# Attention on one core: the first 1024 keys of each softmax sum taken by ScalarE from the maximum products, the rest as before, and the maxima one step further ahead

## The chip, the core and the metric

The kernel runs on one core of a Trainium2 chip. Its engines are TensorE (PE in the profile; PEld is its weight load), VectorE (DVE), ScalarE (ACT), GpSimd (POOL) and SyncE (SP), which issues most transfers. Each engine works through its own list of instructions in order, and semaphores tie the lists together. The metric is the device time of one execution in microseconds. Three runs of the kernel before took 4637.46, 4641.28 and 4643.66 us; the median is 4641.28. The profiled execution took 4642.48 us, and its span from the first to the last instruction is 4640.8 us.

## The reference

One transformer layer over 4096 tokens of width 512, all in float32. Its attention has 16 query heads of 32 values and one shared key and value head:

```python
h = _layernorm(x, axis=-1) * (1 + ca) + sa
qkv = h @ w_attn                      # 16 query heads, one key head, one value head, 32 wide
q, k = rotated(q), rotated(k)         # rotary positions
attn = softmax(q @ k.T * 32 ** -0.5)  # 16 heads x 4096 queries x 4096 keys
x = x + ga * ((attn @ v) @ w_out)
h = _layernorm(x, axis=-1) * (1 + cb) + sb
x = x + gb * (sum over each token's 4 of 16 experts + shared expert)(h)
```

## The kernel before

Four phases follow each other: a projection phase, the attention phase (from about 290 to 3780 us of the span), a phase with the shared expert and the routing, and a phase with the 16 experts. The change lies in the attention phase alone.

The attention phase works in 128 units, one for each of 8 blocks of 512 queries and each of 16 heads. Block 0 and block 7 are written out; blocks 1 to 6 are one loop over blocks with 16 units in its body. Every four heads (a turn, TURNS = 4 in a block) share one set of output buffers. For each unit the kernel needs, for 512 queries against 4096 keys:

- **Scores with keys on partitions.** 32 matmuls (`score`, L669) of 128 keys by 512 queries into a ring of three PSUM banks (`ps_s`, RING = 3). The operands carry two extra rows that subtract the query's maximum. ACT takes the exponential of each (L648) into `probs`: 16 buffers of 128 x 1024, one for a pair of score tiles.
- **Maxima with queries on partitions.** The maximum is needed before the unit's scores, so the same products are made once more, seven steps ahead (LEAD = 7), with queries on partitions: 32 matmuls (`max_product`, L662), eight chunks of 512 keys for each of four tiles of 128 queries, into four banks (`ps_max`). DVE reduces every chunk to its maximum (L753), and four small reductions (`split_maxima`) turn a unit's maxima into the two rows that are placed with the queries by a transfer.
- **Weighted values.** `weigh_group` (L677): 8 matmuls for every four steps add the values, weighed with `probs`, into `ps_acc`.
- **The softmax sum.** POOL adds the pairs 0 to 10 of a unit to one 128 x 1024 buffer (`pool_sum`, L600, ten additions; POOL_PAIRS = 11). `add_weights` (L690) then adds over the keys with a matrix of ones on PE: the ten halves of the pairs 11 to 15 and the two halves of `pool_sum`, 12 matmuls, in step 5 of the next unit (SUM_VISIT = 5). The result takes a place in the ring of score banks, and ACT copies it out (`copy_sums`).

A unit has 16 steps. In a step PE issues score, maximum product, score, maximum product. In the steps 1, 5, 9 and 13 (VISIT = 1, modulo GP = 4) it also issues `weigh_group`; the steps between are called a group of eight pairs below. In the units 2 to 5 of the blocks 1 to 7 step 3 also holds one tile of the output projection of the block before (`project_tile`, L696).

What orders the work: a score waits until the exponential three places earlier is done. The maximum product into a bank waits until DVE has reduced the chunk four places earlier. ACT rewrites a `probs` buffer once PE and POOL have read it in the unit before. `add_weights` waits for POOL's tenth addition. Once in a turn DVE merges the four partial results (`merge_acc`), adds and inverts the sums (`invert`), and multiplies (`scale`, L783); MERGES holds the steps of the next turn in which it does so.

Of the kernel before, what the change touches and what calls it, by code (L numbers as in the profile page):

```python
# [14 lines left out]
P = 128  # L15
# [28 lines left out]
LEAD = 7  # L44
# [7 lines left out]
SUM_VISIT = 5  # L52
SUM_AT = 2 * (SUM_VISIT + 1)
O_STEP = 3
POOL_PAIRS = 11
# [3 lines left out]
MERGES = {(0, 5): (0, 1), (0, 9): (2,), (1, 5): (3,)}  # L59
# [367 lines left out]
def attention_phase(nc, sem, kept, x, w_out, x2, q_parts, inv_rows, k_ext, v_ext, xg, out, sw_gate, sw_up, w_in, win_loaded):  # L427


    with ExitStack() as ctx:  # L430
# [5 lines left out]
        chunk_max = [sb(f"chunk_max{n}", [P, TPB, CHUNKS]) for n in range(2)]  # L436
        neg_pair = sb("neg_pair", [P, TPB, 2])
# [5 lines left out]
        acc_parts = sb("acc_parts", [P, 4, BLK])  # L443
        sum_parts = sb("sum_parts", [P, 4, BLK // HD])
# [22 lines left out]
        inv_stored, inv_spread = sem("inv_stored"), sem("inv_spread")  # L467
        o_done, x2_ready, vstep = sem("o_done"), sem("x2_ready"), sem("vstep2")
# [22 lines left out]
        def tail_sum_event():  # L491
            return UNITS * EVENTS - 1

# [18 lines left out]
        def _(sp):  # L512
# [35 lines left out]
            def finish(u, v, n, copied_sums):  # L548

                sp.wait_ge(acc_copied, u + 1)  # L550
                move(acc_copy[n], acc_parts, v, HD, acc_moved[n])
                sp.wait_ge(exp_done, copied_sums)
                move(sum_copy[n], sum_parts, v, 1, sum_moved[n])

            def unit(b, s, first, last):
                u, v, n = b * H + s, s % HPI, s % 2
                if not first:
# [4 lines left out]
                    finish(u - 1, before, 1 - n, sum_event(u - 1) + 1)  # L562
                if not (last and s == H - 1):
                    place_maxima(u + 1, (v + 1) % HPI, 1 - n)
                if last and s <= KC:
                    load_shared(s)
                if v == 0 and not (isinstance(u, int) and u == 0):
                    spread_inverses(b * TURNS + s // HPI)
# [10 lines left out]
            place_maxima(0, 0, 0)  # L579
            sp.dma_start(x_in[:, :, :], x_tiles[:, 0:TPB, :]).then_inc(xin_loaded, 16)  # L580
# [3 lines left out]
            finish(UNITS - 1, HPI - 1, (UNITS - 1) % 2, tail_sum_event() + 1)  # L584
# [7 lines left out]
        def _(pool):  # L592
            def unit(b, s, first, last):
                u, n = b * H + s, s % 2
                for i in range(1, POOL_PAIRS):
                    pool.wait_ge(exp_done, event(u, 2 * i + 1, first) + 1)
                    if i >= 2:
                        pool.wait_ge(pool_step, u * (POOL_PAIRS - 1) + i - 1)
                    before = probs[0] if i == 1 else pool_sum[n]
# [910 lines left out]
```

## Time and profile before

| | value |
|---|---|
| median of three runs | 4641.28 us |
| profiled execution | 4642.48 us |
| its span | 4640.8 us |
| PE busy | 4498.4 us, 97% |
| DVE busy | 3152.5 us, 68% |
| ACT busy | 2392.8 us, 52% |
| POOL busy | 3393.1 us, 73% |
| mean granted TensorE clock | 0.985 |

Busy time is the time in which an engine has an instruction in work, over the whole span. It is an average over four phases, so what bounds the attention phase is read from stretches inside that phase, from the timeline of a unit, and from the waits. The matmuls of one engine are pipelined: the intervals between their starts tell their cost, not their durations.

### The profile page before, as it was taken

To read this page: it belongs to the slowest core of one execution; us is meant where nothing else is said; L and a number is where in the kernel's file an instruction comes from. 1 tells how busy PE (TensorE), PEld (TensorE's weight loads), DVE (VectorE), ACT (ScalarE), POOL (GpSimd) and SP (SyncE) were. 2 spreads that over 40 slices of the span, in tenths; PEclk is the share of its full clock that TensorE was granted. 3 is DMA by queue.
4 is the path that set the end of the run, shared out by engine and by line. 5 is a ranking of instruction groups with operands and counts; after the bars stand their busy time and mean duration, and the time that the engine had idled before them with its cause. 6 is when DMAs were issued, how large, how long until landed. Compare 5 with 4: busy or idle time off the path is not lost. (4 is left out here: it accounts for less than half of the span.)

```text
span 4640.8 us, 78782 instructions
## 1 busy us (share of the span) xinstructions
PE 4498.4 (97%) x23224; PEld 2727.0 (59%) x23224; DVE 3152.5 (68%) x5553; ACT 2392.8 (52%) x4812; POOL 3393.1 (73%) x1730
## 2 busy tenths in 40 slices
PE   6879999999999999999999999999999979999998
PEld 4546666666566566665666666566666635444566
DVE  4468887788778878877887788778878832522222
ACT  1326666666566666665666566566656643100111
POOL 1329999899889888988998899889988940188011
PEclk9979999999999999999999999999999989999999
DMA  4221111010010001100100010011111022142464
GB/s 154 78 89 42 40 44 31 20 40 22 21 38 22 23 20 39 25 21 20 38 24 21 20 40 22 21 38 24 26 39 43 19 64 67 57 138 78 146 194 102
DMA packets 198973, 232.92 MB, mean 50 GB/s; under 512 B 101181, under 2 KB 101181, under 8 KB 198016
## 3 DMA queue, kind: packets, MB, share of 16 engines
q1 hardware_dynamic: 172880, 186.19, 13.8%
q0 software_dynamic: 14848, 17.12, 1.7%
q10 hardware_dynamic: 10800, 24.25, 1.5%
q8 instruction: 210, 3.44, 0.3%
q14 instruction: 235, 1.93, 0.1%
HBM read 132.17 MB, written 86.07 MB: 47 GB/s over the span
## 5 line engine op out<-in xcount | busy, mean ns | idle before, releaser
L600 POOL TENSOR_TENSOR pool_sum<-pool_sum,probs 128x1024 f32<-128x1024 f32 x1152 | 2754.4, 2391 | 243.1 <-ACT probs L648 150.7
L753 DVE TENSOR_REDUCE chunk_max<-ps_max 128x1 f32<-128x512 f32 x4096 | 2509.7, 682 | 576.1 <-PE ps_max L662 574.8
L648 ACT ACTIVATE probs<-ps_s 128x512 f32<-128x512 f32 x4096 | 2066.8, 624 | 604.6 <-PE ps_s L669 604.3
L669 PE MATMUL ps_s<-q_ext,k_ext 98*128 98x512 f32 x4096 | 1707.4, 417 | 16.9 <-issue 15.5
L662 PE MATMUL ps_max<-k_ext,q_ext 96*128 96x512 f32 x4096 | 1650.2, 405 | 14.4 <-DVE chunk_max L753 9.5
L662 PEld LDWEIGHTS ps_max<-k_ext,q_ext 96*128 96x128 f32 x4096 | 1267.8, 310 | 169.6 <-DVE chunk_max L753 28.4
L669 PEld LDWEIGHTS ps_s<-q_ext,k_ext 98*128 98x128 f32 x4096 | 778.0, 190 | 472.6 <-issue 449.2
L677 PE MATMUL ps_acc<-probs,v_ext 128*32 128x512 f32 x8192 | 988.2, 600 | 1.0 <-ACT probs L648 1.0
L677 PEld LDWEIGHTS ps_acc<-probs,v_ext 128*32 128x32 f32 x8192 | 214.1, 109 | 439.5 <-issue 438.2
L600 POOL TENSOR_TENSOR pool_sum<-probs 128x1024 f32<-128x1024 f32 x128 | 304.0, 2375 | 180.2 <-ACT probs L648 180.0
L690 PE MATMUL ps_s<-probs,v_ext 128*32 128x512 f32 x2560 | 351.3, 592 | 1.0 <-POOL pool_sum L600 1.0
L625 ACT ACTIVATE sum_copy<-ps_s 128x512 f32<-128x512 f32 x128 | 76.5, 597 | 497.9 <-PE ps_s L690 470.6
L1015 POOL TENSOR_SCALAR send<-x_ring,inv 128x512 f32<-128x512 f32 x32 | 67.8, 2119 | 240.7 <-DVE slot_of L1246 239.5
L690 PEld LDWEIGHTS ps_s<-probs,v_ext 128*32 128x32 f32 x2560 | 96.4, 110 | 230.9 <-issue 230.6
L1066 ACT ACTIVATE sig<-ps_g 128x512 f32<-128x512 f32 (+1 forms) x48 | 28.6, 596 | 358.5 <-PE ps_g L1099 358.5
L204 POOL TENSOR_TENSOR early<-by_cos,by_sin 128x256 f32<-128x256 f32 x64 | 46.8, 731 | 204.3 <-DVE by_sin L382 204.3
L1141 PE MATMUL ps_d<-sw_dn,mid 128*128 128x512 f32 (+1 forms) x384 | 177.5, 607 | 0.0
L294 PE MATMUL ps_qkv<-sw_in,h_t 128*128 128x64 f32 (+1 forms) x512 | 152.7, 442 | 25.3 <-ACT h_t L224 25.3
L1099 PE MATMUL ps_g<-h_all,sw_in 128*128 128x512 f32 x384 | 176.9, 604 | 0.0
L617 ACT ACTIVATE acc_copy<-ps_acc 128x512 f32<-128x512 f32 x128 | 76.5, 597 | 188.7 <-PE ps_acc L677 178.7
L1031 POOL DMA_INDIRECT xg<-send,send_to x128 | 129.1, 1009 | 34.7 <-issue 34.6
L1344 POOL TENSOR_TENSOR add_to<-slot_rows,nothing 128x2 int32<-128x2 int32 x16 | 3.0, 185 | 207.1 <-DVE e_out L1447 207.0
(168 smaller groups left out, 2480.6 us busy)
## 6 DMA issues: line engine op xcount, KB each, us to landing
acc_parts<-acc_copy SPq DMA_DIRECT2D x512, 64.0 KB, 2.0
q_ext<-q_part SPq DMA_DIRECT2D x384, 64.0 KB, 1.9
q_part<-early SPq DMA_DIRECT2D x16, 1024.0 KB, 5.6
x_ring<-x SPq DMA_DIRECT2D x64, 256.0 KB, 2.7
wg<-in_L_ffn_w_gate_dram SPq DMA_DIRECT2D x16, 704.0 KB, 5.2
wu<-in_L_ffn_w_up_dram SPq DMA_DIRECT2D x16, 704.0 KB, 7.4
xg<-blank SPq DMA_DIRECT2D x16, 529.0 KB, 3.3
slot_rows<-xg SPq DMA_DIRECT2D x16, 529.0 KB, 3.9
```

The source lines that it names most:

```text
L294: last = pe.matmul(ps_qkv[n][:, lo:hi], h_t[n][:, k, :], w_sb[:, k, lo:hi], start=(k == 0), stop=(k == KC - 1))
L600: pool.tensor_tensor(pool_sum[n][:, :], before[:, :], probs[i][:, :], ALU.add).then_inc(pool_step, 1)
L617: act.activation(acc_copy[n][:, :], ps_acc[:, :], ACT.Copy).then_inc(acc_copied, 1)
L648: act.activation(probs[j][:, m * BLK:(m + 1) * BLK], ps_s[:, place_of(kt, first), :], ACT.Exp, scale=SCALE).then_inc(exp_done, 1)
L662: pe.matmul(ps_max[:, i % 4, :], q_ext[n][0:QROWS, :].rearrange("r (p j) -> r p j", j=TPB)[:, :, j], k_ext[0:QROWS, part * BLK:(part + 1) ...
L669: pe.matmul(ps_s[:, place_of(kt, first), :], k_ext[:, kt * P:(kt + 1) * P], q_ext[v][:, :], start=True, stop=True).then_inc(s_done, 1)
L677: last = pe.matmul(ps_acc[HD * c:HD * (c + 1), :], v_ext[:, kt, 0:HD], probs[kt // 2][:, (kt % 2) * BLK:(kt % 2 + 1) * BLK], start=(g == 0 ...
L690: last = pe.matmul(ps_s[HD * c:HD * (c + 1), place, :], v_ext[:, 0, HD:2 * HD], moving, start=(i < 4), stop=(i >= len(halves) - 4))
L753: ve.tensor_reduce(chunk_max[n][:, i // CHUNKS, i % CHUNKS:i % CHUNKS + 1], ps_max[:, i % 4, :], AX.X, ALU.max).then_inc(max_done, 1)
L1031: pool.indirect_dma_start(out=xg, out_offset=bass.IndirectOffsetOnAxis(ap=send_to[n][:, m:m + 1], axis=0), in_=send[n][:, :], in_offset=No ...
L1099: last = pe.matmul(bank[:, :], w_in[:, k, at:at + P], h_all[:, k, b * BLK:(b + 1) * BLK], start=(k == 0), stop=(k == KC - 1))
L1141: last = pe.matmul(ps_d[j % 2][:, :], mid[0:M, f, j * P:(j + 1) * P], w_dn[0:M, f, :], start=(f == 0), stop=(f == FT))
```

## The change

The sum over the first 1024 keys (the pairs 0 to 3) no longer goes through POOL and PE. ACT computes it from the maximum products, which have queries on partitions and keys along the free axis: for each tile of 128 queries DVE now reduces the first two chunks by one instruction over 1024 keys; ACT scales that maximum into a bias (`first_bias`, 128 x 1), takes the exponential of the two PSUM banks with that bias into a buffer that nobody reads, and lets the instruction's accumulator output give the sum over the free axis (`first_sum`). The sum is relative to the maximum of these 1024 keys, not to that of the row. So DVE also computes the difference of the two (`below`), ACT takes its exponential (`factor`), a transfer brings both to the layout of the other sums, and POOL multiplies them (`scale_first`) into a fifth part that `invert` adds.

POOL still makes ten additions for a unit, over the pairs 4 to 14 instead of 0 to 10. `add_weights` has 4 matmuls instead of 12, those of pair 15 and of `pool_sum`, and moves from step 5 to step 9 of the next unit. The maxima go eight steps ahead instead of seven, and in a step the maximum product now comes before its score. The products that reuse the two banks of the accumulated chunks wait for ACT instead of DVE (`free_bank`). The merging buffers are doubled; the reduction is cut in four pieces instead of two; the multiplication `scale` moves from DVE to POOL, after its fifth addition of the second unit of a turn.

```diff
-LEAD = 7
+LEAD = 8
...
-SUM_VISIT = 5
+SUM_VISIT = 9
...
-POOL_PAIRS = 11
+COUNT_STEP = 5
+POOL_FIRST = 4
+POOL_LAST = 14
+POOL_STEPS = POOL_LAST - POOL_FIRST
+REDUCES = 28
+POOL_SCALES = 5
...
-MERGES = {(0, 5): (0, 1), (0, 9): (2,), (1, 5): (3,)}
+MERGES = {(0, 5): (0,), (0, 9): (1,), (0, 13): (2,), (1, 1): (4,), (1, 5): (3,)}
...
+            def move_first(u, v, n, g):
+                sp.wait_ge(factor_ready, u + 1)
+                for k, src in enumerate((first_sum[n], factor[n])):
+                    sp.dma_start(first_parts[g][v * HD:(v + 1) * HD, k, :], src[:, :]).then_inc(first_moved[n], 16)
...
+            def scale_first(group, g, old):
...
+                pool.tensor_tensor(sum_parts[g][:, 4, :], first_parts[g][:, 0, :], first_parts[g][:, 1, :], ALU.mult).then_inc(first_scaled, 1)
...
-                for i in range(1, POOL_PAIRS):
-                    pool.wait_ge(exp_done, event(u, 2 * i + 1, first) + 1)
+                for i in range(1, POOL_STEPS + 1):
+                    pool.wait_ge(exp_done, event(u, 2 * (POOL_FIRST + i) + 1, first) + 1)
...
+            def sum_first(u, n, t, moved):
+
+
+                act.wait_ge(max_done, u * REDUCES + t * (CHUNKS - 1) + 1)
+                act.activation(first_bias[t % 2][:, :], chunk_max[n][:, t, 0:1], ACT.Copy, scale=-SCALE).then_inc(bias_ready, 1)
+                if moved is not None:
+                    act.wait_ge(first_moved[n], 32 * moved)
+                act.wait_ge(bias_ready, u * TPB + t + 1)
+                act.activation(unused[:, :], ps_max[:, 0:2, :].rearrange("p a n -> p (a n)"), ACT.Exp, bias=first_bias[t % 2][:, :],
+                               scale=SCALE, accum_out=first_sum[n][:, t:t + 1]).then_inc(first_summed, 1)
+
+            def find_factor(u, n):
+                act.wait_ge(below_ready, u + 1)
+                act.activation(factor[n][:, :], below[n][:, :], ACT.Exp, scale=SCALE).then_inc(factor_ready, 1)
...
+                        if m == 0 and j % GP == VISIT and not (last and s + ahead >= H):
...
+                            sum_first(u + ahead, parity, jj // GP, moved)
...
+            def free_bank(u, i):
+
+
+                if 0 <= (i - 4) % CHUNKS < 2:
+                    pe.wait_ge(first_summed, u * TPB + (i - 4) // CHUNKS + 1)
+                else:
+                    pe.wait_ge(max_done, u * REDUCES + reduced(i - 4))
...
-                halves = [probs[kt // 2][:, (kt % 2) * BLK:(kt % 2 + 1) * BLK] for kt in range(2 * POOL_PAIRS, KT)]
+                halves = [probs[kt // 2][:, (kt % 2) * BLK:(kt % 2 + 1) * BLK] for kt in range(2 * POOL_LAST + 2, KT)]
...
-                    score(u, v, 2 * j, first)
...
-                        if m:
-                            score(u, v, 2 * j + 1, first)
...
-                            pe.wait_ge(max_done, (u + 1) * KT + 2 * (j + LEAD) + m - 3)
+                            free_bank(u + ahead, 2 * jj + m)
                             max_product((v + ahead) % HPI, 2 * jj + m)
+                        score(u, v, 2 * j + m, first)
...
+                t, part = i // CHUNKS, i % CHUNKS
+                if part < 2:
+                    ve.tensor_reduce(chunk_max[n][:, t, 0:1], ps_max[:, 0:2, :].rearrange("p a n -> p (a n)"), AX.X, ALU.max).then_inc(max_done, 1)
```

PE around the sums of a unit, before: `weigh_group` of the pairs 0 to 3 and then `add_weights` in step 5, with the scores of the next step behind it (block 0, third unit).

```order
L677 MATMUL ps_acc<-probs0,v_ext 32x512 x2
L677 MATMUL ps_acc<-probs1,v_ext 32x512 x2
L677 MATMUL ps_acc<-probs2,v_ext 32x512 x2
L677 MATMUL ps_acc<-probs3,v_ext 32x512 x2
L690 MATMUL ps_s<-probs11,v_ext 32x512 x2
L690 MATMUL ps_s<-probs12,v_ext 32x512 x2
L690 MATMUL ps_s<-probs13,v_ext 32x512 x2
L690 MATMUL ps_s<-probs14,v_ext 32x512 x2
L690 MATMUL ps_s<-probs15,v_ext 32x512 x2
L690 MATMUL ps_s<-pool_sum0,v_ext 32x512 x2
L669 MATMUL ps_s<-q_ext3,k_ext 128x512
L662 MATMUL ps_max<-k_ext,q_ext0 128x512
```

And now, in step 9:

```order
L743 MATMUL ps_max<-k_ext,q_ext1 128x512
L758 MATMUL ps_s<-q_ext3,k_ext 128x512
L766 MATMUL ps_acc<-probs4,v_ext 32x512 x2
L766 MATMUL ps_acc<-probs5,v_ext 32x512 x2
L766 MATMUL ps_acc<-probs6,v_ext 32x512 x2
L766 MATMUL ps_acc<-probs7,v_ext 32x512 x2
L779 MATMUL ps_s<-probs15,v_ext 32x512 x2
L779 MATMUL ps_s<-pool_sum0,v_ext 32x512 x2
L743 MATMUL ps_max<-k_ext,q_ext1 128x512
L758 MATMUL ps_s<-q_ext3,k_ext 128x512
```

Four rows of two matmuls are gone. After every `weigh_group` a maximum product (q_ext as the stationary operand) now comes first, where a score (k_ext as the stationary operand) came first.

ACT from the copy of the values to that of the sums, before (steps 2 to 9 of a unit of block 0):

```order
L617 ACTIVATE acc_copy0<-ps_acc 128x512
L648 ACTIVATE probs2<-ps_s 128x512 x2
L648 ACTIVATE probs3<-ps_s 128x512 x2
L648 ACTIVATE probs4<-ps_s 128x512 x2
L648 ACTIVATE probs5<-ps_s 128x512 x2
L625 ACTIVATE sum_copy0<-ps_s 128x512
L648 ACTIVATE probs6<-ps_s 128x512 x2
L648 ACTIVATE probs7<-ps_s 128x512 x2
L648 ACTIVATE probs8<-ps_s 128x512 x2
L648 ACTIVATE probs9<-ps_s 128x512 x2
```

And now, of the same steps, the last ones:

```order
L717 ACTIVATE probs5<-ps_s 128x512
L688 ACTIVATE first_bias1<-chunk_max0 128x1
L692 ACTIVATE unused,first_sum0<-ps_max,first_bias1 128x1024
L717 ACTIVATE probs5<-ps_s 128x512
L717 ACTIVATE probs6<-ps_s 128x512 x2
L717 ACTIVATE probs7<-ps_s 128x512 x2
L717 ACTIVATE probs8<-ps_s 128x512 x2
L697 ACTIVATE factor0<-below0 128x4
L717 ACTIVATE probs9<-ps_s 128x512
L688 ACTIVATE first_bias0<-chunk_max1 128x1
L692 ACTIVATE unused,first_sum1<-ps_max,first_bias0 128x1024
L717 ACTIVATE probs9<-ps_s 128x512
```

In the steps 1, 5, 9 and 13 a bias and an exponential over 1024 columns stand between the step's two exponentials; `factor` stands once in a unit, ahead of step 9.

## Rows read from the trace of the kernel before

**Rows 1.** Profile page, part 1: busy us, share of the span, instructions.

```profile
PE 4498.4 (97%) x23224; PEld 2727.0 (59%) x23224; DVE 3152.5 (68%) x5553; ACT 2392.8 (52%) x4812; POOL 3393.1 (73%) x1730
```

**Rows 2.** Busy us (instructions) of PE, PEld, DVE, ACT, POOL; PE clock; DMA.

```profile
400.00:600.00 200.00, 200.00 (x1179) 125.08 (x1178) 164.64 (x284) 131.14 (x262) 185.10 (x79) 1.00 0.15 41
3000.00:3200.00 200.00, 200.00 (x1143) 122.59 (x1143) 159.37 (x276) 124.08 (x248) 174.83 (x74) 1.00 0.12 32
```

**Rows 3.** Costliest groups of instructions: busy us, mean ns | idle before, releaser.

```profile
L600 POOL TENSOR_TENSOR pool_sum<-pool_sum,probs 128x1024 f32<-128x1024 f32 x1152 | 2754.4, 2391 | 243.1 <-ACT probs L648 150.7
L753 DVE TENSOR_REDUCE chunk_max<-ps_max 128x1 f32<-128x512 f32 x4096 | 2509.7, 682 | 576.1 <-PE ps_max L662 574.8
L648 ACT ACTIVATE probs<-ps_s 128x512 f32<-128x512 f32 x4096 | 2066.8, 624 | 604.6 <-PE ps_s L669 604.3
L662 PEld LDWEIGHTS ps_max<-k_ext,q_ext 96*128 96x128 f32 x4096 | 1267.8, 310 | 169.6 <-DVE chunk_max L753 28.4
L669 PEld LDWEIGHTS ps_s<-q_ext,k_ext 98*128 98x128 f32 x4096 | 778.0, 190 | 472.6 <-issue 449.2
L690 PE MATMUL ps_s<-probs,v_ext 128*32 128x512 f32 x2560 | 351.3, 592 | 1.0 <-POOL pool_sum L600 1.0
```

**Rows 4.** Timeline of PE and its weight loads: start us, us, instruction, idle before.

```profile
2013.29 0.19 PEld L669 LDWEIGHTS ps_s<-q_ext,k_ext 98*128 98x128 f32 x1 [0.84 <-issue]
2013.29 0.50 PE L669 MATMUL ps_s<-q_ext,k_ext 98*128 98x512 f32 x1
...
2013.87 0.40 PE L669 MATMUL ps_s<-q_ext,k_ext 98*128 98x512 f32 x1
...
2017.27 1.92 PE L677 MATMUL ps_acc<-probs,v_ext 128*32 128x512 f32 x16
...
2019.13 0.50 PE L669 MATMUL ps_s<-q_ext,k_ext 98*128 98x512 f32 x1
...
2023.12 1.92 PE L677 MATMUL ps_acc<-probs,v_ext 128*32 128x512 f32 x16
...
2027.54 0.50 PE L669 MATMUL ps_s<-q_ext,k_ext 98*128 98x512 f32 x1
```

**Rows 5.** Timeline of ACT in the same unit.

```profile
2001.77 0.60 ACT L625 ACTIVATE sum_copy<-ps_s 128x512 f32<-128x512 f32 x1 [3.89 <-PE ps_s L690]
...
2013.83 4.02 ACT L648 ACTIVATE probs<-ps_s 128x512 f32<-128x512 f32 x8 [1.81 <-PE ps_s L669]
...
2027.68 0.60 ACT L625 ACTIVATE sum_copy<-ps_s 128x512 f32<-128x512 f32 x1 [3.82 <-PE ps_s L690]
```

**Rows 6.** Timeline of DVE, one group of eight chunks.

```profile
2014.07 4.88 DVE L753 TENSOR_REDUCE chunk_max<-ps_max 128x1 f32<-128x512 f32 x8 [0.96 <-PE ps_max L662]
```

**Rows 7.** ACT's groups by form: busy us, mean ns | idle before, releaser.

```profile
L224 ACT ACTIVATE h_t<-ps_t,mod_cols 128x128 f32<-128x128 f32 x128 | 47.9, 463 | 30.0 <-PE ps_t L277 30.0
L1066 ACT ACTIVATE sig<-ps_g 128x512 f32<-128x512 f32 x40 | 23.9, 597 | 313.5 <-PE ps_g L1099 313.5
L652 ACT ACTIVATE exp_warm<-blank 128x1 f32<-128x1 f32 x1 | 0.2, 203 | 0.0
```

**Rows 8.** Timeline of POOL: block 0, then a unit of the loop.

```profile
357.80 2.40 POOL L600 TENSOR_TENSOR pool_sum<-probs 128x1024 f32<-128x1024 f32 x1
...
382.89 2.39 POOL L600 TENSOR_TENSOR pool_sum<-probs 128x1024 f32<-128x1024 f32 x1
...
1021.27 22.08 POOL L600 TENSOR_TENSOR pool_sum<-pool_sum,probs 128x1024 f32<-128x1024 f32 x9 [0.69 <-ACT probs L648]
```

**Rows 9.** Groups by form: POOL's products, DVE's scale, PE's projection.

```profile
L204 POOL TENSOR_TENSOR early<-by_cos,by_sin 128x256 f32<-128x256 f32 x64 | 46.8, 731 | 204.3 <-DVE by_sin L382 204.3
L205 POOL TENSOR_TENSOR k_rows<-by_cos,by_sin 128x48 f32 x64 | 24.7, 387 | 0.0
L696 PE MATMUL ps_acc<-wo_sb,att_t 128*128 128x512 f32 x224 | 100.7, 592 | 0.0
```

**Rows 10.** Timeline of PE at the last sums of the phase.

```profile
3771.89 2.34 PE L690 MATMUL ps_s<-probs,v_ext 128*32 128x512 f32 x18 [0.96 <-POOL pool_sum L600]
```

More of the change, by code:

```diff
@@ L635, in unit @@
                 halves[1 - n] = b * (H // 2) + (s - 1 - (1 - n)) // 2
-                group = b * TURNS + s // HPI if s % HPI == 1 and not (isinstance(b, int) and b == 0 and s == 1) else None
+                group = b * TURNS + s // HPI if s % HPI == 1 and not (isinstance(b, int) and b == 0 and s <= 1 + HPI) else None
                 for j in range(PAIRS):
@@ new lines, in split_maxima, with merge_acc @@
+                ve.tensor_reduce(neg_parts[:, :, 2], chunk_max[n][:, :, 0:1], AX.X, ALU.max)
+                chain.step(ve.tensor_reduce(neg_parts[:, :, 1].bitcast(F32R), chunk_max[n][:, :, :], AX.X, ALU.max))
+                ve.tensor_reduce(max_parts[n][:, 1, :].bitcast(F32), neg_parts[:, :, 0:2], AX.X, ALU.add).then_inc(parts_ready, 1)
+                ve.tensor_reduce(below[n][:, :], neg_parts[:, :, 0::2], AX.X, ALU.add).then_inc(below_ready, 1)
+            def merge_acc(group, g, i):
+                at = slice(i * P, (i + 1) * P)
+                if i == 0:
@@ L769, in merge_acc @@
                     for n in range(2):
                         ve.wait_ge(acc_moved[n], 128 * (group + 1))
-                ve.tensor_reduce(weighed[:, at], acc_parts[:, :, at].rearrange("p c n -> p n c"), AX.X, ALU.add).then_inc(acc_merged, 1)
-            def invert(group):
+                    if not (isinstance(group, int) and group == 0):
+                        ve.wait_ge(att_ready, group)
+                ve.tensor_reduce(weighed[:, at], acc_parts[g][:, :, at].rearrange("p c n -> p n c"), AX.X, ALU.add).then_inc(acc_merged, 1)
@@ L779, in invert @@
                 ve.reciprocal(inv_row[:, :], sums[:, :]).then_inc(inverted, 1)
-            def scale(group, k):
-                ve.wait_ge(inv_spread, 16 * HPI * (group + 1))
-                ve.tensor_tensor(att_t[:, k, :], weighed[:, :], inv_sum[:, :], ALU.mult).then_inc(att_ready, 1)
             def read_tile(b, i, bank):
@@ L848, in _ @@
             group = NB * TURNS - 1
-            merge_acc(group, 0)
-            merge_acc(group, 1)
-            invert(group)
-            ve.wait_ge(acc_merged, 2 * (group + 1))
+            for i in range(TPB):
+                merge_acc(group, (TURNS - 1) % 2, i)
+            invert(group, (TURNS - 1) % 2)
+            ve.wait_ge(acc_merged, TPB * (group + 1))
             ve.wait_ge(inv_spread, 16 * HPI * (group + 1))
```

127 lines of the change are left out of this document (86 added, 41 removed).

## The prediction

> **What bounds the kernel now.** I read the busy shares first [rows 1]: PE 97%, everything else under 75%. An average over four phases proves little, so the next view is a table of stretches inside the attention phase [rows 2]: PE is busy in 200.00 of 200 us at granted clock 1.00 (its upper level, 2.4 GHz), in block 0 and in the loop. The groups of instructions [rows 3] then say who waits for whom: DVE and ACT wait for PE (575 and 604 us), and PE's weight loads wait for DVE for 28 us in all. So PE's issue sets the pace, and a unit is read from PE's timeline [rows 4] and from the copies of the sums on ACT [rows 5]: 2001.77 to 2027.68, 25.91 us.
>
> A unit is four groups. From the first score behind one block of weighed values to the next it takes 2019.13 - 2013.29 = 5.84 us, of which the block takes 2019.13 - 2017.27 = 1.86. Where the sums stand behind the block it takes 2027.54 - 2023.12 = 4.42 [rows 4]. The sums therefore cost 4.42 - 1.86 = 2.56 us.
>
> **Part 1, matmuls removed.** A unit has 12 sum matmuls, each two passes of PE: 2560 rows are 20 passes for the ten halves of `probs` in 128 units [rows 3], and the two halves of `pool_sum` add 4. 2.56 / 24 = 0.107 us for a pass. Eight matmuls go, 16 passes, 1.71 us for each of 128 units: **-219 us**. They stand on the engine that never idles, so all of it is gained as long as PE goes on setting the pace. The rest of the working is about that.
>
> **Part 2, the maximum product comes first behind a block.** The first score behind a block shows 0.50 us where a later one shows 0.40, and its weight load begins no earlier than the matmul [rows 4]: 0.10 us of a 0.19 us load is not hidden there. Now a maximum product stands there, whose load takes 0.310 against 0.190 [rows 3]. If the hidden part stays 0.09, 0.12 us more is open. That falls four times in each of about 126.5 units with products, 506 times: **+61 us**. Bounds: 0 if the load is pulled ahead, 106 if all 0.31 is open. I take 61, since the row shows this very place.
>
> The Trainium skill ("TensorE: Matmul & The Clock Gate", Part 2, Step-by-step) says that weight loads are pulled ahead of matmuls in flight where row groups do not conflict or a background buffer is free. By it the order would cost nothing and the sum would be 61 us lower. The trace disagrees at this place: the load starts with its matmul, after 0.84 us of idle.
>
> **Part 3, ACT in the loop that frees the banks.** This is the wait that is added: the weight load of the fifth product of each tile waits for ACT's accumulated sum instead of DVE. The score of that pair, and all of PE, is queued behind it. I follow one group from the moment 0 at which its first product loads.
>
> - The product is done at 0.62 (the 0.50 seen for a first matmul, and 0.12), its score 0.235 later, and the first exponential starts about 0.90. Eight exponentials take 4.02 us [rows 5], 0.503 each; the seventh belongs to the step's first score, and the slot behind it opens at 0.90 + 7 x 0.503 = 4.42.
> - DVE takes eight reductions in 4.88 [rows 6], 0.61 each. Starting at 0.66 it has finished four at 3.10 and the one over 1024 columns at about 4.30 (0.682 and 512 columns more at about 1 ns). ACT's bias does not wait for it.
> - The bias takes 0.20 (a 128 x 1 instruction, [rows 7]) and 0.05 to be seen by the next: 4.67.
> - The exponential over 1024: 0.597 for 512 columns and 0.203 for one [rows 7] make 0.39 for 512 more; a 128 x 128 instruction with two pointer operands takes 0.463, about 0.16 above the line, so 0.08 for one pointer. 1.07 in all; I take 1.1. Done at 5.77, seen by PE at 5.82, plus the accumulator's read-out, which no row shows.
>
> PE wants the bank at 5.84 + 0.12 = 5.96. Without a read-out 0.14 us is to spare. The read-out cannot be below nothing; a pass as long as the exponential would be 1.0. The nearest row is a small ACT instruction, 0.20, which I take: 0.06 us late. Of a unit's four groups the one with the sums has their 0.86 us to spare, and in 28 units step 3's projection covers another, so 3 x 128 - 28 = 356 groups count: **+21 us** (0 to 306).
>
> The Trainium skill ("ScalarE: Activation LUTs", What ACT_TABLE_LOAD costs) gives 280 ns and 0.833 ns a column with one pointer operand, 1.13 us here, an estimate that would put the sum 11 us higher. The 0.597 us row fits its line without a pointer.
>
> ACT's own load stays below PE's: 4.02 + 0.25 + 1.3 is under 5.96, and the ring of score banks is not touched, since the score that needs the late exponential comes two pairs into the next group. The copies of values and sums start as before, behind the block.
>
> **Part 4, POOL.** It keeps ten additions and gets two products in four units. In the written-out blocks ten additions take 382.89 - 357.80 = 25.09 us, back to back; in the loop nine take 22.08, so ten 24.6 [rows 8]. `scale`, 128 x 512: 731 ns for 256 columns and 387 for 48 [rows 9] make 1.15; `scale_first` 0.33; with gaps 0.41 a unit. POOL needs 25.0 (loop) and 25.5 (written out). PE's unit becomes 25.91 - 1.71 + 0.48 + 0.18 = 24.86. So POOL falls behind by 0.14 or 0.64 us a unit. It may: its first addition needs the pair of step 5, 6.5 us behind that group's start, it ends 24.6 to 25.1 later, and the sums in step 9 of the next unit are due about 36.4: 5 us of slack. The projection (100.7 / 28 = 3.6 us a tile, [rows 9]) gives POOL 3.6 us back in four units of a block. The loop stays inside the slack (12 x 0.14); block 0 passes it by 16 x 0.64 - 5 = 5 us, block 7 by 1: **+6 us** (0 to 52, the latter with PE at 24.2 us a unit).
>
> **Part 5, the ends.** Before the first scores six tiles of maxima now go through DVE and ACT in turn: about 2.6 us from a tile's second product to its freed bank, in which DVE has 1.2 us of other work: **+7 us**. Behind the last unit the sums waited 0.96 us for POOL [rows 10]. Now POOL begins its ten additions in step 5 instead of 1, about 9 us into that unit, and ends at 34; PE is there at about 24: **+11 us** (8 to 14).
>
> **At nothing.** The reductions of DVE change little and DVE idles 575 us for PE's products. The two transfers more in a unit stand on SP behind `factor` of step 9; behind them is the move of the sums of step 10, and after that the next unit's loads: no one is late. POOL's `scale` waits for the spread inverses, asked for early in that unit and used in its second half; the five additions behind it are in the slack. `invert` waits for `scale_first`, which POOL does in the unit before. If POOL's slack is used up, all of these cost PE directly.
>
> **Sum.** -219 + 61 + 21 + 6 + 7 + 11 = -113. From the profiled execution: 4642.5 - 113 = 4529.5; the median of the runs is 1.2 lower than that execution, so **4528 us**, 2.4% faster.
>
> **Rivals.**
>
> *POOL becomes the bound.* The loads are hidden or the read-out is free, PE's unit falls to 24.2, and POOL at 25.0 to 25.5 runs out of slack in every block. For: POOL's 25.09 back to back. Against: the open load in rows 4. -219 + 52 + 7 + 11 = -149: 4492 us.
>
> *ACT's loop becomes the bound.* From the fifth product over seven exponentials, the reduction, the bias and the accumulating exponential back to the fifth product. Each 0.1 us of read-out or of waiting beyond 0.14 costs 36 us. The other parts leave 134 us of gain, so it turns slower from a read-out of 0.14 + 134 / 356 = 0.52 us; with one as long as the exponential, 0.86 x 356 = 306, the time is 4642 - 134 + 306 = 4814 us. For it: only 0.14 us is to spare, and no row shows an accumulator output. Against: a small instruction takes 0.2. Half way, at 0.3 to 0.5, it is 4565 to 4632.
>
> *The matmuls removed were not on the path.* Then the time stays. Against it: rows 2, PE without idle time.
>
> **How the numbers follow.** Forecast (4500 to 4580) 0.50; POOL as the bound (4470 to 4500, and a little below) 0.20; ACT's loop with a middling read-out (4580 to 4632) 0.13; gain and loss cancel 0.05; ACT's loop slower 0.12. About 0.2% (9 us) is what a measurement of this kernel can tell from no change. Faster 0.50 + 0.20 + 0.13 = 0.83, same 0.05, slower 0.12. The range 4470 to 4635 leaves out the slow case and a few hundredths below.
>
> **What would show it.** PE at the sums: 8 passes, 0.86 us behind the block. The weight load of the first product behind a block: open for about 0.22 us. PE's loads of the fifth product: idle, released by ACT's line of the accumulating exponential, near 0.06 us each in three groups of four; that instruction's duration, and a second row if the read-out is one. POOL: hardly idle, and PE's first pass over `pool_sum` waiting for it in block 0 and at the last unit. A unit of 24.8 to 24.9 us between copies of the sums. Wrong would be a unit near 25.9, or PE waiting for ACT by more than 0.5 us a group.

## The result, and the profile after

The changed kernel takes 4511.68 us (median of four runs, 4510.11 to 4513.36) against 4642.47 us for the kernel before on the same chip: ratio 0.972, 95% interval 0.9704 to 0.9737. It is 131 us faster; 113 were forecast (4528 us, range 4470 to 4635).

The profile page of the changed kernel, part 1 (busy us, share of the span, instructions), answers to [rows 1]:

```profile
PE 4336.1 (96%) x21176; PEld 2642.4 (59%) x21176; DVE 3097.0 (69%) x5330; ACT 3096.7 (69%) x6476; POOL 3426.1 (76%) x1793
```

PE loses 162 us of busy time and stays the busiest. ACT gains 704 us and grows from 52% to 69%. The costliest groups (busy us, mean ns | idle before, releaser) answer to [rows 3]; the read-out's row is from the view that keeps shapes apart:

```profile
L648 POOL TENSOR_TENSOR pool_sum<-pool_sum,probs 128x1024 f32<-128x1024 f32 x1152 | 2745.9, 2384 | 107.1 <-ACT probs L717 0.9
L717 ACT ACTIVATE probs<-ps_s 128x512 f32<-128x512 f32 x4096 | 2127.4, 610 | 302.4 <-PE ps_s L758 287.8
L743 PEld LDWEIGHTS ps_max<-k_ext,q_ext 96*128 96x128 f32 x4096 | 1265.9, 309 | 644.9 <-ACT unused L692 441.3
L842 DVE TENSOR_REDUCE chunk_max<-ps_max 128x1 f32<-128x1024 f32 x512 | 622.5, 1216 | 21.0 <-PE ps_max L743 20.4
L692 ACT ACTIVATE unused<-ps_max,first_bias 128x1024 f32<-128x1024 f32 x512 | 570.6, 1115 | 20.0 <-ACT first_bias L688 2.0
L688 ACT ACTIVATE first_bias<-chunk_max 128x1 f32<-128x1 f32 x512 | 104.5, 204 | 87.6 <-DVE chunk_max L842 87.6
L692 ACT ACTIVATION_READ_ACCUMULATOR unused<-ps_max,first_bias 128x1 f32 x512 | 99.0, 193 | 0.0
```

The third line is the trap of this profile. It says that the weight loads of the products idled 441 us with ACT's accumulating exponential as the releaser, which reads like the rival "ACT's loop becomes the bound". The timeline of one group in the loop says otherwise (start us, us, engine, line, instruction [idle before <- releaser]):

```profile
1906.31 0.31 PEld L743 LDWEIGHTS ps_max<-k_ext,q_ext 96*128 96x128 f32 x1 [0.84 <-ACT unused L692]
1906.31 0.62 PE L743 MATMUL ps_max<-k_ext,q_ext 96*128 96x512 f32 x1
...
1910.38 1.92 PE L766 MATMUL ps_acc<-probs,v_ext 128*32 128x512 f32 x16
...
1910.62 0.20 ACT L688 ACTIVATE first_bias<-chunk_max 128x1 f32<-128x1 f32 x1
...
1910.85 1.12 ACT L692 ACTIVATE unused<-ps_max,first_bias 128x1024 f32<-128x1024 f32 x1
...
1911.87 0.19 ACT L692 ACTIVATION_READ_ACCUMULATOR unused<-ps_max,first_bias 128x1 f32 x1
...
1912.23 0.31 PEld L743 LDWEIGHTS ps_max<-k_ext,q_ext 96*128 96x128 f32 x1 [0.84 <-ACT unused L692]
1912.24 0.62 PE L743 MATMUL ps_max<-k_ext,q_ext 96*128 96x512 f32 x1
...
1916.32 1.92 PE L766 MATMUL ps_acc<-probs,v_ext 128*32 128x512 f32 x16
...
1919.03 0.62 PE L743 MATMUL ps_max<-k_ext,q_ext 96*128 96x512 f32 x1
```

The loads in this timeline are those of the fifth product of a tile, the one that waits for ACT's sum. The load idles 0.84 us before 1912.23, exactly as the score's load did in the kernel before, where it waited for nothing but the block's end [rows 4]. ACT's read-out ends at 1912.06, 0.17 us ahead of the load. The releaser named is only the semaphore that came last; the wait itself is the block of weighed values. Whether 0.17 is really time to spare is what E3 and E4 test.

Two more readings from these rows. The group takes 1912.23 - 1906.31 = 5.92 us where it took 5.84 [rows 4]; over all such groups between 700 and 3000 us the medians are 5.94 and 5.83. With the sums behind it, a block takes 1919.03 - 1916.32 = 2.71 us, against 1912.24 - 1910.38 = 1.86 without: 0.85 us for eight passes, where 24 passes cost 2.56 before. The copies of the sums on ACT give the unit, as in [rows 5]:

```profile
1894.56 0.60 ACT L676 ACTIVATE sum_copy<-ps_s 128x512 f32<-128x512 f32 x1
...
1919.23 0.60 ACT L676 ACTIVATE sum_copy<-ps_s 128x512 f32<-128x512 f32 x1
...
1943.74 0.60 ACT L676 ACTIVATE sum_copy<-ps_s 128x512 f32<-128x512 f32 x1
```

These two units take 24.67 and 24.51 us, and most units of the loop 24.58, against 25.85 to 25.91 before. Forecast were 24.86.

POOL in block 0, and PE's first pass over the sums waiting for it there and behind the last unit (the latter answers to [rows 10]):

```profile
605.71 2.38 POOL L648 TENSOR_TENSOR pool_sum<-probs 128x1024 f32<-128x1024 f32 x1
608.23 22.62 POOL L648 TENSOR_TENSOR pool_sum<-pool_sum,probs 128x1024 f32<-128x1024 f32 x9
630.80 2.37 POOL L648 TENSOR_TENSOR pool_sum<-probs 128x1024 f32<-128x1024 f32 x1
```

```profile
605.89 0.62 PE L779 MATMUL ps_s<-probs,v_ext 128*32 128x512 f32 x2 [1.33 <-POOL pool_sum L648]
...
3643.26 1.07 PE L779 MATMUL ps_s<-probs,v_ext 128*32 128x512 f32 x2 [12.57 <-POOL pool_sum L648]
```

POOL works without a gap here, 25.09 us for ten additions, and PE's unit follows it. In the loop POOL costs PE nothing: between 1000 and 3000 us 19 loads of the sums are put down to POOL, at most 0.3 us each and 5.7 us in all, but the other 135 loads of this kind idle the same 0.3 us each (40.3 us in all) with no releaser.

The last copy of the sums comes at 3645.25 us instead of 3774.73, 129.5 us earlier, and the profiled spans differ by 129.3: the whole difference has arisen by the end of the attention phase.

### The profile page after: what moved, and what is told of

The parts are those of the page before. It is cut to its first block and busy times, and to the rows that moved or that the text cites. A ratio compares the mean times of both kernels' runs of the same rounds, so it can differ in the third digit from the quotient of the medians.

```text
span 4511.5 us, 76126 instructions
## 1 busy us (share of the span) xinstructions
PE 4336.1 (96%) x21176; PEld 2642.4 (59%) x21176; DVE 3097.0 (69%) x5330; ACT 3096.7 (69%) x6476; POOL 3426.1 (76%) x1793
## 3 DMA queue, kind: packets, MB, share of 16 engines
q1 hardware_dynamic: 209744, 186.73, 14.6%
## 5 line engine op out<-in xcount | busy, mean ns | idle before, releaser
L717 ACT ACTIVATE probs<-ps_s 128x512 f32<-128x512 f32 x4096 | 2127.4, 610 | 302.4 <-PE ps_s L758 287.8
L844 DVE TENSOR_REDUCE chunk_max<-ps_max 128x1 f32<-128x512 f32 x3072 | 1927.1, 683 | 457.6 <-PE ps_max L743 449.7
L743 PE MATMUL ps_max<-k_ext,q_ext 96*128 96x512 f32 x4096 | 1764.7, 433 | 44.2 <-ACT unused L692 22.4
L758 PE MATMUL ps_s<-q_ext,k_ext 98*128 98x512 f32 x4096 | 1643.3, 402 | 1.2 <-ACT probs L717 1.0
L758 PEld LDWEIGHTS ps_s<-q_ext,k_ext 98*128 98x128 f32 x4096 | 795.1, 194 | 22.7 <-ACT probs L717 12.6
L842 DVE TENSOR_REDUCE chunk_max<-ps_max 128x1 f32<-128x1024 f32 x512 | 622.5, 1216 | 21.0 <-PE ps_max L743 20.4
L692 ACT ACTIVATE unused<-ps_max,first_bias 128x1024 f32<-128x1024 f32 x512 | 570.6, 1115 | 20.0 <-ACT first_bias L688 2.0
L866 DVE TENSOR_REDUCE weighed<-acc_parts 128x128 f32<-128x512 f32 x128 | 135.9, 1064 | 46.1 <-issue 45.2
L1469 ACT ACTIVATE esig<-ps_gu 128x256 f32<-128x256 f32 (+1 forms) x48 | 18.3, 382 | 214.8 <-PE ps_gu L1495 214.8
L688 ACT ACTIVATE first_bias<-chunk_max 128x1 f32<-128x1 f32 x512 | 104.5, 204 | 87.6 <-DVE chunk_max L842 87.6
```

Of the source, the lines that this page charges most:

```text
L692: act.activation(unused[:, :], ps_max[:, 0:2, :].rearrange("p a n -> p (a n)"), ACT.Exp, bias=first_bias[t % 2][:, :], scale=SCALE, accum_ ...
L717: act.activation(probs[j][:, m * BLK:(m + 1) * BLK], ps_s[:, place_of(kt, first), :], ACT.Exp, scale=SCALE).then_inc(exp_done, 1)
L743: pe.matmul(ps_max[:, i % 4, :], q_ext[n][0:QROWS, :].rearrange("r (p j) -> r p j", j=TPB)[:, :, j], k_ext[0:QROWS, part * BLK:(part + 1) ...
L758: pe.matmul(ps_s[:, place_of(kt, first), :], k_ext[:, kt * P:(kt + 1) * P], q_ext[v][:, :], start=True, stop=True).then_inc(s_done, 1)
L842: ve.tensor_reduce(chunk_max[n][:, t, 0:1], ps_max[:, 0:2, :].rearrange("p a n -> p (a n)"), AX.X, ALU.max).then_inc(max_done, 1)
L844: ve.tensor_reduce(chunk_max[n][:, t, part - 1:part], ps_max[:, i % 4, :], AX.X, ALU.max).then_inc(max_done, 1)
```

## Experiments

Each ratio is against the kernel before, run on the same chip. Times are also compared with the 4511.68 us of the changed kernel, which may have run on another chip; the medians of the kernel before differ by up to 3 us between these sets of runs (4642.47 to 4645.6).

### E1: the kernel before, with the product ahead of its score

```diff
-                    score(u, v, 2 * j, first)
                     for m in range(2):
...
-                        if m:
-                            score(u, v, 2 * j + 1, first)
...
+                        score(u, v, 2 * j + m, first)
```

> The kernel before with one edit: in each step the maximum product is issued ahead of its score, so a product and not a score comes first behind every block of weighed values. Theory (the longer weight load stands open there): a group grows by 0.09 to 0.12 us, 506 groups, +46 to +61 us over the kernel before, 4688 to 4703 us; POOL, at 25.0 us a unit, has room under PE's 26.3. Rival (the 0.09 us by which a group of the changed kernel is longer is a wait for ACT's accumulated sum): there is no such wait here, so no change, 4642 us.

Measured: 4697.18 us, ratio 1.0112 (1.0095 to 1.0129), 53 us slower than its kernel before. Two neighbouring blocks, the loads behind them:

```profile
2009.71 0.31 PEld L662 LDWEIGHTS ps_max<-k_ext,q_ext 96*128 96x128 f32 x1 [0.84 <-DVE chunk_max L751]
...
2015.64 0.31 PEld L662 LDWEIGHTS ps_max<-k_ext,q_ext 96*128 96x128 f32 x1 [0.84 <-DVE chunk_max L751]
```

The group is 5.93 us (median 5.94, as in the changed kernel), and the unit 26.30 us, 0.39 more than 25.91. The order alone costs 53 us, without any work of ACT. The releaser is DVE here and ACT in the change, with the same 0.84 us: the name says nothing about the price.

The Trainium skill ("TensorE: Matmul & The Clock Gate", Part 2, Step-by-step) has weight loads pulled ahead of matmuls in flight where the row groups do not conflict or the load goes to the background weight buffer; if either held at this place, this order would be free. The traces of all three kernels show no such pull-ahead here: the load begins with the end of the block. Which of the page's conditions fails is not shown.

### E2: the kernel before, with four sum matmuls instead of twelve

```diff
-                halves = [... for kt in range(2 * POOL_PAIRS, KT)]
+                halves = [... for kt in range(KT - 2, KT)]
```

The sums of the pairs 11 to 14 are left out.

> The kernel before with the eight sum matmuls of the pairs 11 to 14 left out (the softmax sum lacks these keys and has a small constant added), nothing else. Theory (PE sets the pace): 1.71 us less in each of 128 units, -219 us, and some 10 to 15 us back where POOL at 25.1 us a unit runs out of slack in the written-out blocks: 4423 to 4440 us. Rival (the matmuls were not on the path, or POOL holds every unit at 25 us): the units stay above 25 us, 4530 us or more.

Measured: 4502.04 us, 0.9695 (0.9679 to 0.9712), some 60 to 80 us above what was expected. Apart from the units with the projection and the ends of blocks, three units in four of the loop take 24.13 to 24.19 us: 1.72 less than before, which is Part 1's 16 passes by 0.107 us. The fourth takes 26.1 to 27.7. DVE and PE in that unit:

```profile
1778.24 3.99 DVE L773 TENSOR_REDUCE weighed<-acc_parts 128x256 f32<-128x1024 f32 x2
...
1782.88 0.31 PEld L664 LDWEIGHTS ps_max<-k_ext,q_ext 96*128 96x128 f32 x1 [1.59 <-DVE chunk_max L755]
1782.88 0.63 PE L664 MATMUL ps_max<-k_ext,q_ext 96*128 96x512 f32 x1 [1.15 <-DVE chunk_max L755]
```

DVE merges two halves one after the other, 3.99 us, the maxima behind them come late, and PE waits 1.15 us. In the kernel before, the longer unit hid nearly all of this: there the same unit takes 26.1, against 25.85 to 25.91. So the removal of the matmuls alone brings 142 of the 219 us, and E5 and E10 follow the merges that hold up a part of the rest. The prediction had DVE at nothing, without seeing that this rests on the edits to the merges.

### E5: E2 with the merges cut in four pieces

```diff
-MERGES = {(0, 5): (0, 1), (0, 9): (2,), (1, 5): (3,)}
+MERGES = {(0, 5): (0,), (0, 9): (1,), (0, 13): (2, 4), (1, 1): (3,), (1, 5): (5,)}
...
-                at = slice(half * BLK // 2, (half + 1) * BLK // 2)
+                at = slice(half * P, (half + 1) * P)
```

> The kernel before without the eight sum matmuls of the pairs 11 to 14 (as in the run with four sum matmuls), and with DVE's merging reduction cut in four pieces of about 1.05 us in the steps 5, 9 and 13 of a turn's first unit and step 1 of its second, instead of two of 2.03 us in step 5. In the run without the cut one unit in four took 26.1 us where the others took 24.15. Theory (the sums' matmuls behind step 5 had covered DVE's 4 us of merging, and without them PE waits for DVE): those units fall to about 24.2 to 24.5 us, some 45 to 55 us less, 4445 to 4460 us. Rival (POOL, not DVE, holds that unit): no change, 4502 us.

Measured: 4486.81 us, 0.9656 (0.9639 to 0.9672), 25 us or more above what was expected. One unit in four still takes 25.97 us. The waits between 1000 and 3000 us (us in total, times, longest):

```profile
ACT acc_copy L619 <- DVE weighed L773: 50.0, 19, 2.6
PEld ps_max L664 <- DVE chunk_max L755: 24.0, 133, 0.3
```

PE's single long wait is gone, but ACT's copy of the values now stands behind the fourth piece, 2.6 us each time: there is one buffer, and the pieces read it later than the two halves did. The exponentials queue behind that copy, as E10 tests.

### E10: E5 with the merging buffers doubled

```diff
-        acc_parts = sb("acc_parts", [P, 4, BLK])
+        acc_parts = [sb(f"acc_parts{n}", [P, 4, BLK]) for n in range(2)]
...
-                    act.wait_ge(acc_merged, TPB * group)
+                    act.wait_ge(acc_merged, TPB * (group - 1))
```

(`sum_parts` in the same way.)

> The kernel of E5 (the kernel before, eight sum matmuls fewer so that pairs 11 to 14 are left out of the sums, merges cut in four) with the buffers that the merges read doubled, so that ACT's copy of the values waits for the merge of the turn before the last. Theory (the one unit in four of 25.97 us in E5 is ACT's copy waiting for the fourth piece, with the one buffer): that unit comes to 24.15 like the others, 1.8 us in each of some 28 to 30 units, 4433 to 4445 us, and the wait of ACT's copy for DVE's merge is gone. Rival (DVE's merging work itself holds the maxima, wherever it stands): 4470 to 4487, and that unit stays above 25.5 us with PE's loads of the products waiting for DVE.

Measured: 4463.78 us, 0.961 (0.9593 to 0.9626), between the two theories. The wait of ACT's copy is gone, as the theory had it, and the long unit falls from 25.97 to 25.05 us, not to 24.15. In one such unit:

```profile
1776.10 1.09 DVE L774 TENSOR_REDUCE weighed<-acc_parts 128x128 f32<-128x512 f32 x1
...
1782.33 1.08 DVE L774 TENSOR_REDUCE weighed<-acc_parts 128x128 f32<-128x512 f32 x1
...
1788.11 1.82 DVE L786 TENSOR_TENSOR att_t<-weighed,inv_sum 128x512 f32<-128x512 f32 x1
```

```profile
PEld ps_max L665 <- DVE chunk_max L756: 27.3, 148, 0.4
```

The multiplication stays on DVE in this kernel, 1.82 us, and DVE is busy 24.33 of that unit's 25.07 us. I read from this that DVE itself is the bound here, which is the rival's mechanism, though its 25.5 us or more did not come; no run takes the multiplication alone out of this kernel. The change moves it to POOL, and there PE's loads of the products wait only 2.6 us for DVE's reductions in the same stretch.

A part of DVE's time looks like waiting and not work. POOL's next addition begins while the multiplication of 1788.11 is under way:

```profile
1789.46 2.72 POOL L601 TENSOR_TENSOR pool_sum<-pool_sum,probs 128x1024 f32<-128x1024 f32 x1
```

The multiplication ends at 1789.93, 0.47 us behind that start. This holds for all 113 multiplications on DVE between 1000 and 3000 us in the six kernels that have them there (before, E1, E2, E5, E10, E8): each ends 0.467 to 0.479 us after the start of POOL's next addition, and lasts 0.80 to 2.80 us according to how much of the addition in work was left when it began.

### E3: the changed kernel, with an exponential over 512 keys

```diff
-                act.activation(unused[:, :], ps_max[:, 0:2, :].rearrange("p a n -> p (a n)"), ACT.Exp, ...
+                act.activation(unused[:, 0:BLK], ps_max[:, 0, :], ACT.Exp, ...
```

> The changed kernel with the accumulating exponential over 512 columns instead of 1024 (the sum lacks the keys 512 to 1023 and has a small constant added): ACT frees the banks about 0.43 us sooner in every group. Theory (ACT's loop has about 0.1 us to spare): same time, 4512 us within 6. Rival (ACT's loop sets the group): up to 0.09 us less in 484 groups, about 4468 us.

Measured: 4505.26 us, 0.9704 (0.9688 to 0.972). ACT frees the banks 0.43 us sooner (1.01 us from the bias's start to the read-out's end, instead of 1.44), and the unit is 24.58 us as before the edit:

```profile
1904.16 0.19 ACT L695 ACTIVATION_READ_ACCUMULATOR unused<-ps_max,first_bias 128x1 f32 x1
...
1904.96 0.31 PEld L746 LDWEIGHTS ps_max<-k_ext,q_ext 96*128 96x128 f32 x1 [0.84 <-ACT unused L695]
```

The read-out now ends 0.61 us ahead of the load, and the load still idles 0.84 us with ACT as its releaser: 255.7 us in all between 1000 and 3000 us, against 256.5 in the changed kernel. So ACT's loop sets nothing in the loop's groups. The time is 6.4 us below the changed kernel, just outside the 6 that the theory allowed. The two traces differ by 10.9 us, 6.6 of them ahead of the first copy of the sums (376.41 instead of 383.01 us): 3.0 before the first score's exponential, and 3.6 in the first unit behind it. So at the start of the phase the length of ACT's exponential does cost time. Stretches of the first unit, E3's and then the changed kernel's (columns as in [rows 2]):

```profile
340.00:343.00 3.00, 3.00 (x14) 2.73 (x13) 2.80 (x5) 2.56 (x6) 0.00 (x0) 1.00 0.00 0
...
346.00:349.00 3.00, 3.00 (x8) 2.33 (x8) 1.82 (x3) 2.23 (x4) 0.00 (x0) 0.50 0.00 0
```

Before the first score PE waits for ACT at every tile of maxima (mostly 1.79 us each in the changed kernel, 1.36 in E3), and its granted clock is 0.50 (the lower level, 1.2 GHz). In E3 it is at 1.00 from 340 us on; in the changed kernel it is still 0.50 up to 349 us. The first block of values comes 8.0 us behind the first score in E3 and 11.25 us in the changed kernel (338.59 to 349.84), where PE also waits 1.16 us for ACT's sum.

### E4: the changed kernel, with a copy on ACT between bias and exponential

```diff
+                act.activation(spare[:, :], blank[:, 0, 0:BLK // 2], ACT.Copy)
```

> The changed kernel with one more ACT instruction, a copy of 128 x 256 that nobody reads, between the bias and the accumulating exponential: ACT frees the banks about 0.3 us later. Theory (0.12 us to spare): 0.17 us late in some 356 groups, +60 us, 4570 us; POOL's waits in the written-out blocks shrink by a few us. Rival 1 (nothing to spare now): 0.29 us in 356 to 484 groups, +103 to +140 us, 4615 to 4650 us. Rival 2 (ample room): no change.

Measured: 4526.08 us, 0.9746 (0.973 to 0.9763): 14.4 us more than the change, not 60. The timeline shows why the size missed:

```profile
1904.90 0.20 ACT L689 ACTIVATE first_bias<-chunk_max 128x1 f32<-128x1 f32 x1
1905.01 0.40 ACT L692 ACTIVATE spare<-blank 128x256 f32<-128x256 f32 x1
1905.31 1.10 ACT L694 ACTIVATE unused<-ps_max,first_bias 128x1024 f32<-128x1024 f32 x1
1906.31 0.19 ACT L694 ACTIVATION_READ_ACCUMULATOR unused<-ps_max,first_bias 128x1 f32 x1
...
1906.55 0.31 PEld L745 LDWEIGHTS ps_max<-k_ext,q_ext 96*128 96x128 f32 x1 [0.85 <-ACT unused L694]
...
1912.52 0.31 PEld L745 LDWEIGHTS ps_max<-k_ext,q_ext 96*128 96x128 f32 x1 [0.87 <-ACT unused L694]
```

The copy lasts 0.40 us but overlaps both neighbours and fills the 0.03 us in which the exponential waited for the bias. From the bias's start to the read-out's end it is 1.60 us instead of 1.44: a delay of 0.16. Now the load follows 0.05 us behind the read-out, where 0.17 us lay between them in the changed kernel, so it does wait, and 0.12 us were to spare before. The rest of the delay reaches PE: the median group is 5.97 us instead of 5.94, and 0.03 us in 484 groups is the 14.4 us. Here the loop binds.

### E6: the changed kernel, POOL with eight additions

```diff
-POOL_LAST = 14
+POOL_LAST = 12
```

The pairs 13 and 14 are left out of the sums; PE's matmuls stay four.

> The changed kernel with eight of POOL's ten additions (the pairs 13 and 14 are left out of the sum, which has a small constant added). Theory (POOL is short only in the written-out blocks and behind the last unit): all units outside those with the projection at 24.58 us, 12 us less there, and 5 us less of the wait behind the last unit, 4495 us; the loop's units stay at 24.58. Rival (POOL holds the loop's units too): they fall below 24.5, 4480 us or less.

Measured: 4491.92 us, 0.9672 (0.9656 to 0.9688), 3 us from what was expected. The units of the loop stay at 24.58 us, the late units of block 0, which took 25.0 to 26.1 us, fall to the same 24.58, and the wait behind the last unit shrinks from 12.57 to 1.27 us, where 5 us less were expected. POOL costs only in the written-out blocks and at the end.

### E7: the changed kernel, with the score first again

```diff
+                        score(u, v, 2 * j + m, first)
                         if maxima:
...
-                        score(u, v, 2 * j + m, first)
```

> The changed kernel with the score ahead of its maximum product in each step, as before the change. Theory (the longer load stands open when a product comes first): a unit's PE work falls by 0.38 us to 24.2, -48 us; POOL needs about 24.95 us (loop) and 25.5 (written out), so it then stops PE for some 20 to 25 us more: about 4487 us, with PE waiting for POOL in the loop too. Rival 1 (product first is needed, since ACT's sum comes 0.1 us later otherwise): PE waits for ACT in every group, 4512 us or more. Rival 2 (POOL does not matter): 4464 us.

Measured: 4501.63 us, 0.9691 (0.9674 to 0.9707): 10 us better than the change, where the 0.39 us a unit of E1 would have made 50. The unit is 24.42 us, not 24.2. The waits between 1000 and 3000 us:

```profile
ACT first_bias L688 <- DVE chunk_max L842: 69.9, 181, 0.4
...
PEld ps_s L758 <- ACT probs L717: 17.4, 85, 0.8
```

The bias waits for DVE's 1024-key reduction (33.9 us in the same stretch of the changed kernel), ACT's exponentials slip behind it, and now the scores wait for those. These 17.4 us are 0.2 us for each of some 80 units, most of what separates 24.42 from the 24.17 of E2's undisturbed units. So with PE faster, DVE and ACT bind here, by these waits, and not POOL, whose 15 releases are again the ordinary 0.3 us; no run removes the waits to prove it.

### E8: E7 with the multiplication of the weighed values on DVE

```diff
-MERGES = {..., (1, 1): (4,), (1, 5): (3,)}
+MERGES = {..., (1, 1): (4,), (1, 5): (3,), (1, 9): (5,)}
```

> As the run with the score first, and the multiplication by the inverse sums back on DVE, in step 9 of a turn's second unit. Theory: POOL has 0.32 us a unit less, 24.6 (loop), which fits its slack between two projections, so only the written-out blocks wait: about 4470 us, faster than both kernels. Rival (DVE's 0.8 to 1.5 us delay the maxima): one unit in four longer by up to 1 us, 4490 us.

Measured: 4516.25 us, 0.9722 (0.9706 to 0.9738), 14.6 us more than E7. The rival had the mechanism right, but put the time at 4490.

```profile
PEld ps_max L734 <- DVE chunk_max L835: 16.5, 76, 0.8
```

Of four units the one behind the multiplication takes 24.7 to 25.6 us (24.4 in E7), since PE now waits for DVE (3.5 us in E7). POOL is the better place for this multiplication even though POOL is the busier of the two in the attention phase: on DVE it takes 2.13 us (mean of 19), ending behind POOL's addition as in E10, and 1.28 on POOL.

### E9: E7 with five additions of POOL in the last unit

```diff
-                for i in range(1, POOL_STEPS + 1):
+                for i in range(1, (TAIL_STEPS if last and s == H - 1 else POOL_STEPS) + 1):
...
-            add_weights(UNITS - 1, 1, tail_sum_event(), TAIL_PLACE)
+            add_weights(UNITS - 1, 1, tail_sum_event(), TAIL_PLACE, TAIL_STEPS)
```

> The kernel of E7 (score first) with one more edit: in the last unit alone POOL adds five pairs and not ten, and PE takes the ten halves left over as sum matmuls (12 matmuls and 2 of pool_sum) before it waits for POOL. Theory (the wait behind the last unit is POOL's late start in step 5 and nothing else): five additions of 2.5 us less take away about 12.5 of the 13.69 us, the rest passes behind the added matmuls, 20 more passes of 0.107 us cost 2.1: about 4491 us, 10 to 11 below E7. Rival (POOL is already behind when the last unit begins, or PE comes out of the wait for a transfer all the same): 4497 to 4502, with PE still waiting several us in that place.

Measured: 4491.83 us (4487.04 to 4494.63), 0.9668 (0.9652 to 0.9684), as the theory said. PE behind the last unit, in E7 and then in E9:

```profile
3628.89 1.07 PE L779 MATMUL ps_s<-probs,v_ext 128*32 128x512 f32 x2 [13.69 <-POOL pool_sum L648]
```

```profile
3618.30 2.76 PE L781 MATMUL ps_s<-probs,v_ext 128*32 128x512 f32 x24
3620.88 1.03 PE L781 MATMUL ps_s<-pool_sum,v_ext 128*32 128x512 f32 x4
```

No wait is left. This is the fastest kernel here that computes the whole result, 20 us below the change and 152 below the kernel before.

## Why the prediction was right, and where it was off

The direction was right, the time was within 16 us, and the main mechanism, matmuls removed from the engine that sets the pace, was right too; one step failed (Part 3), and other terms were mis-sized. That only 16 us are left is in part luck: Parts 2 and 3 were together some 32 us too dear, Parts 4 and 5 some 10 us too cheap, and 5 us arose where no term stood, most of them in the first unit. By its own steps:

- **Part 1, matmuls removed: right.** 1.71 us a unit forecast; E2's undisturbed units are 1.72 us shorter, and the changed kernel's sums take 0.85 us.
- **Part 2, the product first behind a block: right mechanism, somewhat large.** +61 us forecast, from 0.12 us more of open load. E1 gives 0.39 us a unit, 53 us in all. At the place itself the 0.12 us is there: from the first matmul behind a block to the next it is 0.46 us with the product first and 0.34 with the score first (medians over the loop, in the changed kernel and E1 against the kernel before). The group grows by 0.10 only, since the remaining matmuls of the group take 0.02 us less.
- **Part 3, ACT's loop: the step that failed.** +21 us forecast (0.06 us late in 356 groups), and found are 1.7 us, two waits of PE in the first unit (1.16 and 0.59), and nothing in the loop: the median group is 5.94 us in the changed kernel, in E1, where ACT has no part in it, and in E3, where ACT is 0.43 us sooner. From the group's first load the bias starts at 4.31 us where 4.42 was worked out, and the read-out ends at 5.75 where 5.97 was. Of this 0.22 us, 0.11 is the seven exponentials and the first score coming earlier, and 0.10 the read-out: it is a row of its own and 0.193 us long, as guessed from a small instruction (0.20), but it begins 0.10 us before the exponential's row ends and so adds 0.10. The exponential was right: 1.115 us for a forecast of 1.1. (The Trainium skill, "ScalarE: Activation LUTs", What ACT_TABLE_LOAD costs, gave the estimate 1.13; the trace lies between.)
- **These three together, in a unit of the loop.** -1.72 + 0.39 + 0 = -1.33 us; the changed kernel's units differ by -1.32. Over 127 intervals between copies of the sums that is -168 us where -219 + 61 + 21 = -137 was forecast.
- **Part 4, POOL: right place, half the size.** Waits only in the written-out blocks, as forecast, +6 against about +12: block 0's intervals shrank by 15.07 us in all where 16 x 1.32 = 21.1 would have been free of POOL (+6.0), and five intervals of block 7 lose another 6.3. PE's unit was 0.28 us shorter than forecast, so POOL fell behind faster. E6, with two additions fewer, takes the waits of block 0 away.
- **Part 5, the ends: nearly right.** The first score's exponential is 9.8 us later (339.26 against 329.47), forecast +7. In E3 it comes 3.0 us sooner (336.28), so that much hangs on the length of ACT's exponential; no run separates the rest from the one step more of lead. The wait behind the last unit is 12.57 instead of 0.96, +11.6 for a forecast of +11.
- **The sum.** -168 + 12 + 9.8 + 11.6 = -135 against -129.5 between the traces. Most of the remaining 5 us can be seen in the first unit, for which no term stood: from its first score to its first block it takes 11.25 us against 8.47 before, with the wait of 1.16 us for ACT's sum and the granted clock at 0.50 up to 349 us, where before it was 1.00 from 336 us on; the next group has the wait of 0.59. About 1 us lies in the intervals of blocks 1 to 6, which differ from those before by -2.2 to +0.4.
- **At nothing: true of this change, on a condition that was not named.** E2, E5 and E10 show that PE's shorter unit uncovers DVE's merges (1.15 us of PE in one unit of four), then the one buffer, then DVE's load. The forecast took the edits to the merges for neutral. On the kernel before without the eight matmuls, cutting the merges and doubling their buffers bring 38 us (4502.04 to 4463.78); in the changed kernel itself only the multiplication was moved back, with the score first (E8, 14.6 us).
- **The rivals.** ACT's loop as the bound: refused by E3 in all but the first unit, and E4 shows how near it was, 0.12 us a group. (Its half-way times were added up a little short: 0.5 us of read-out gives 0.36 x 356 = 128 us and so 4636, not 4632.) POOL as the bound: in E7, where the loads are as in the kernel before, DVE and ACT bind first in the loop and POOL only in the written-out blocks. Not on the path: refused by the result.

## What to carry to other kernels

In this kernel, work taken off the engine that never idles was gained only as far as the next engine's lumps allowed: look for the long instructions of the other engines (here two merges of 2 us in a row) that the old pace hid, and cut or move them in the same change. A releaser with hundreds of microseconds in the costliest groups may be only the last semaphore at a place where the engine waits for its own work; compare the end of the releaser with the start of the waiting instruction before calling it a bound. An instruction put into a chain costs less than its row where the rows of one engine overlap (0.16 us for a row of 0.40 in E4), so measure a delay at the end of the chain. Before moving an operation between two engines, look at what the other engine is doing at its side: the length of a row may hang on it, as that of DVE's multiplication does here.

## What was not expected of the hardware

- An activation with an accumulator output leaves two rows: the exponential, 1115 ns for 128 x 1024, and a read-out of 193 ns that overlaps its last 0.10 us.
- Behind a block of weighed values the first weight load is not hidden. From the first matmul to the next it is 0.34 us with a score first (load 190 ns) and 0.46 with a product first (load 310 ns), where later ones follow each other at 0.23 to 0.24. The order costs 0.39 us a unit of four groups.
- The same multiplication of 128 x 512 takes 1281 ns on POOL (mean of 20 in the changed kernel) and 0.80 to 2.80 us on DVE (means 1.5 in E2, 1.76 in E10, 1.85 in E5 and 2.13 in E8). On DVE its end follows POOL: all 113 end 0.47 to 0.48 us behind the start of POOL's next addition. That it waits for the addition in work is read from this alone; no run has POOL idle there.
